# Bfloat16 scratch in an FFT convolution, and a second buffer for the combine weights of an expert layer

### Which function is being tuned?

```python
xn = _layernorm(x)                       # x: (8, 4096, 1024)
# convolution branch
k_f = rfft(kern, n=2*L); u_f = rfft(xn, n=2*L, axis=1)
y = irfft(u_f * k_f.T[None], n=2*L, axis=1)[:, :L, :]
y = gelu(y + xn * D)
a, g = split(y @ W_out + b_out, 2, axis=-1)
conv = a * sigmoid(g)
# expert branch: combine (t, e) holds the 2 chosen weights of 16
h1 = einsum('td,edi->tei', xf, We1) + be1
h3 = einsum('td,edi->tei', xf, We3) + be3
yo = einsum('tei,eid->ted', silu(h1) * h3, We2) + be2
ffn = einsum('te,ted->td', combine, yo) + silu(xf @ ws1 + bs1) * (xf @ ws3 + bs3) @ ws2 + bs2
return x + conv + ffn
```

### Which lines change?

In p3 the two scratch tiles of the complex multiplications become bfloat16. In p6 the combine weights get two buffers and two semaphores; the loads for tiles 0 and 1 are issued at the start, and the load for tile `ts+2` is issued in block `ts`, after the expert loads of tile `ts+1` and the load of `abuf`, ahead of the store of `mtile`.

```diff
-        tw1 = S3("p3_tw1", [128, 512])
-        tw2 = S3("p3_tw2", [128, 512])
+        tw1 = S3("p3_tw1", [128, 512], BF16)
+        tw2 = S3("p3_tw2", [128, 512], BF16)
...
-        cmb6 = S6("p6_cmb", [128, 4096], BF16)
+        cmb6 = [S6(f"p6_cmb{j}", [128, 4096], BF16) for j in range(2)]
...
-        scm6 = cx.newsem("p6cm")
+        scm6 = [cx.newsem(f"p6cm{j}") for j in range(2)]
...
         def cm6load(g, ts):
-            if ts >= 1:
-                g.wait_ge(cv.h, prod_cv(ts - 1, 15))
+            if ts >= 2:
+                g.wait_ge(cv.h, prod_cv(ts - 2, 15))
             src = ap(D["dCMBT"], ts * 256, [(0, 128), (L, 16), (1, 256)])
-            g.dma_start(out=ap(cmb6, 0, [(4096, 128), (256, 16), (1, 256)]),
-                        in_=src).then_inc(scm6.h, 16)
-            scm6.val += 16
+            g.dma_start(out=ap(cmb6[ts % 2], 0, [(4096, 128), (256, 16), (1, 256)]),
+                        in_=src).then_inc(scm6[ts % 2].h, 16)
+            scm6[ts % 2].val += 16
...
             cm6load(g, 0)
+            cm6load(g, 1)
             she_load(g, 0)
...
-                        v.wait_ge(scm6.h, 16 * (ts + 1))
+                        v.wait_ge(scm6[ts % 2].h, 16 * (ts // 2 + 1))
...
-                        cmv = ap(cmb6, e * 256, [(4096, 128), (0, 4), (1, 256)])
+                        cmv = ap(cmb6[ts % 2], e * 256, [(4096, 128), (0, 4), (1, 256)])
...
                 if ts + 1 < NTS:
-                    cm6load(g, ts + 1)
                     she_load(g, ts + 1)
                 if ts + 2 < NTS:
                     abuf_load(g, ts + 2)
+                    cm6load(g, ts + 2)
                 g.wait_ge(cv.h, evac_cv(ts))
                 dst = ap(D["dM"], ts * 256, [(L, 128), (128 * L, 8), (1, 256)])
```

### Where does the old version spend its time?

The page is one execution under the profiler, slowest core; times in us unless marked ns, Lnnn a source line. Parts: engine busy times, 40 slices in busy tenths (PEclk is TensorE's granted clock), DMA queues, the critical chain, the costliest instruction groups (busy, mean ns, idle before and its releaser), DMA issues.

```text
span 11527.9 us, 92713 instructions; the slowest of 8 cores (11457.3 to 11527.9 us)
## 1 busy us (share of the span) xinstructions
PE 4926.8 (43%) x26752; PEld 2740.6 (24%) x26752; DVE 4930.9 (43%) x9126; ACT 2338.3 (20%) x3389; POOL 2228.3 (19%) x3656
## 2 busy tenths in 40 slices
PE   0002655666556666664222222222333555445442
PEld 0001222222222222222111111111113443334331
DVE  6245333443334433333666666664432333223222
ACT  1022333333333333332222222221110000000000
POOL 1001232332323222222111111110011111111110
PEclk9999777777777776665555555555666777777776
DMA  4400222222222222111000000001035444554457
GB/s 135 100 14 23 55 51 50 63 56 55 58 50 56 56 53 58 50 42 33 20 21 21 21 20 21 20 20 38 26 56 79 72 73 68 69 68 76 66 67 174
DMA packets 471658, 620.67 MB, mean 54 GB/s; under 512 B 285073, under 2 KB 330513, under 8 KB 470114
## 3 DMA queue, kind: packets, MB, share of 16 engines
q0 software_dynamic: 223152, 513.42, 22.0%
q1 hardware_dynamic: 144034, 75.11, 2.7%
q10 hardware_dynamic: 103968, 26.22, 1.4%
HBM read 389.99 MB, written 259.13 MB: 56 GB/s over the span
## 4 chain that ended last, share of the span: by engine, by line
PE 32%; DVE 28%; DMA 16%; ACT 9%; issue 7%; POOL 4%; another core or an unknown queue 1%; DVEq 1%; ACTq 1%; SPq 0%; POOLq 0%
DMA p_h<-dH 9%; PE PS L1363 9%; PE PS L1368 8%; PE PS L1549 7%; POOL dKLOC L920 3%; DVE p_h L1567 3%; PE PS L538 2%; PE PS L1259 2%; DMA dKLOC<-p_xbuf 2%; DMA dH<-p_h 2%; ACT L1074 1%; ACT L548 1%; PE PS L1028 1%; DVEq L187 1%
## 5 line engine op out<-in xcount | busy, mean ns | idle before, releaser
L1549 PE MATMUL PS<-p_h,p_w 128*128 128x256 bf16 x8192 | 1156.7, 314 | 1180.7 <-DVE p_h L1573 1180.7
L1549 PEld LDWEIGHTS PS<-p_h,p_w 128*128 128x128 bf16 x8192 | 912.0, 112 | 1425.6 <-issue 1213.5
L1363 PE MATMUL PS<-xnF,p_w 128*128 128x512 bf16 x4608 | 1199.9, 408 | 91.7 <-ACT p_h L1391 91.7
L1567 DVE SCALAR_TENSOR_TENSOR p_h<-p_h,sb_be_t,p_s 128x256 bf16<-128x256 bf16 x1024 | 495.8, 484 | 1619.8 <-DMA p_h<-dH 1535.6
L1368 PE MATMUL PS<-xnF,p_w 128*128 128x512 bf16 x4608 | 1146.2, 394 | 0.0
L561 DVE TENSOR_TENSOR p_tw<-p_gbuf,s_t1r 128x512 bf16<-128x512 bf16 x128 | 54.4, 425 | 2098.9 <-ACT p_gbuf L549 2098.9
L920 POOL DMA_DIRECT2D dKLOC<-p_xbuf x1024 | 599.2, 763 | 1614.3 <-ACT p_xbuf L552 1600.6
L1054 PE MATMUL PS<-s_i1a,p_ybuf 128*128 128x256 bf16 x512 | 208.2, 407 | 1418.8 <-DVE p_ybuf L1126 1418.8
L1499 POOL DMA_DIRECT2D p_s<-dS x272 | 206.2, 758 | 2277.4 <-PE PS L1549 2277.4
L1363 PEld LDWEIGHTS PS<-xnF,p_w 128*128 128x128 bf16 x4608 | 476.1, 103 | 708.1 <-issue 315.8
L538 PE MATMUL PS<-p_grb,s_s2wr 128*128 128x256 bf16 x256 | 74.9, 395 | 1318.0 <-DVE p_gib L566 1283.0
(11 more groups left out here) (282 smaller groups left out, 9111.3 us busy)
## 6 DMA issues: line engine op xcount, KB each, us to landing
dS<-p_s POOLq DMA_DIRECT2D x576, 128.0 KB, 2.3
dH<-p_h POOLq DMA_DIRECT2D x576, 128.0 KB, 2.5
p_s<-dS POOLq DMA_DIRECT2D x256, 256.0 KB, 3.4
p_h<-dH POOLq DMA_DIRECT2D x256, 256.0 KB, 3.5
p_w<-we POOLq DMA_DIRECT2D x48, 1024.0 KB, 16.8
p_x<-x SPq DMA_DIRECT2D x64, 512.0 KB, 6.2
dKLOC<-p_xbuf POOLq DMA_DIRECT2D x1024, 32.0 KB, 2.0
p_k<-dKLOC POOLq DMA_DIRECT2D x512, 64.0 KB, 2.3
```

Of the source, the lines that this page charges most:

```text
L1363: ins = t.matmul(b1, w1b[u % 2][:, dc * 512 + ic * 128: dc * 512 + ic * 128 + 128], cx.xnF[:, dc * L + ts * 512: dc * L + ts * 512 + 512], ...
L1549: ins = t.matmul(og, wsrc[:, ic * H + dc * 128: ic * H + dc * 128 + 128], buf[:, ic * 256:ic * 256 + 256], start=False, stop=(e == 16 and ...
L1567: vw(); vo(v.scalar_tensor_tensor(hstr[e % 2][:, sl], hstr[e % 2][:, sl], bcol[:, 0:1], sstr[e % 2][:, sl], ALU.add, ALU.mult))
```

### How long did it take before?

| what | value |
|---|---|
| time, median of 3 | 11526.87 us |
| the profiled execution's own time | 11529.43 us |
| its span (slowest core) | 11527.9 us |
| spans of the 8 cores | 11457.3 to 11527.9 us |
| PE busy | 4926.8 us (43%) |
| DVE busy | 4930.9 us (43%) |
| ACT busy | 2338.3 us (20%) |
| POOL busy | 2228.3 us (19%) |
| p3: first start to last start of DVE line L1137 and L1107 | 5321.3 (L1107) to 7820.3 us (L1137) |
| in 6000 to 7000 us (p3) | DVE busy 637.52, PE 282.99, PEclk 0.55 |
| in 9000 to 10000 us (p6) | PE busy 504.73, DVE 302.66, PEclk 0.75 |

### What was predicted before the run?

The prediction took waits to set the end of both stages: vector operations plus one fixed idle per iteration in p3, the combine-weight load in p6. 11527 - 613 + 54 = 10968 us, given as 10965 us, range 10890 to 11035 us.

### What happened to the run time?

Change in run time: -5.8%.

The kernel became faster. The ratio of the changed kernel to the kernel before is 0.9415, 95% interval 0.9357 to 0.9474. Applied to the 11526.87 us of before that is 10853 us (10786 to 10921 us). The median of ten runs was 10915.11 us. It includes runs in which the cores of one die showed a lower granted clock and which the ratio leaves out, and so do the medians of the experiments. The forecast was 10965 us with a range of 10890 to 11035 us: the direction was right, and by the ratio the gain was larger than the range allowed, though the interval still reaches into the range.

A forecast was written before the change was run, and what follows sets the result against it.

The forecast's parts named there:

- The convolution: Convolution stage p3: 18 operations per iteration fall from 692 to 426 ns, 4.79 us per iteration, 613 us in 128.
- The strongest rival: In p3 another chain, such as the channel loads, keeps the old period: nothing gained, 11581 us; no separate chance given.
- The start of the expert stage and its first boundary: Expert stage p6: a second load at the start costs 55 us, the first boundary gets back 36 us: +19 us.
- The step that the next tile's loads wait behind the combine-weight load: At p6 tile ends, input loads still queue behind it; if they no longer waited, about 10430 us, 6 in 100.
- The remaining 14 boundaries: Later p6 tile boundaries: the 4.60 us eviction moves behind the stall, about 2.5 us exposed, 14 times: +35 us.
- the stall remains: At p6 tile ends the load for tile ts+2 is issued at the same moment, so its 55.4 us still delay work.

### Why was the prediction right and where it was wrong?

The main cause of the measured outcome is the bfloat16 scratch of the convolution stage: changed alone it gave a ratio of 0.9335 (0.9216 to 0.9454), against 0.9415 (0.9357 to 0.9474) for both edits, and the stage took 1886.7 us, down from 2499.0 us. The lowest runs say the same with less spread: 11455.78 us before, 10830.75 us with the scratch alone, 10789.23 us with both. The reason that the time came out below the forecast's range lies in the main in the expert stage, forecast to lose 54 us: it took 2877.1 us in the mean of the eight cores instead of 2947.9 us. Below, a boundary is the time from the last expert's multiplication of a tile to the first of the next tile, and the stall is the part of it in which the vector engine waits behind the combine-weight load (1 MB, the same 8 KB for each of 128 partitions).

- The convolution, right. The forecast was 613 us off the path, because the vector engine idles once per iteration only, on work that the edit leaves alone. The trace shows 612.2 us less, the operation at 425 instead of 692 ns, and the idle time at 676.7 us instead of 677.0 us. The strongest rival, another chain taking over at the old period, did not appear.
- The start of the expert stage and its first boundary, right in sum by luck. The forecast was 55 us lost to a second combine-weight load and 36 us back, +19 us; core 2 shows 42.6 us lost and 24.5 us back, +18.1 us. Each term was some 12 us too large, and the two errors cancel.
- The step that the next tile's loads wait behind the combine-weight load, right. With that load reading as many distinct pieces of another tensor it landed in 9.7 us, the boundaries fell from 46.4 us (the mean of the whole change) to 19.0 us, and the kernel took 10275.4 us. The second buffer alone does not help, since the load is still issued at the end of a tile.
- The remaining 14 boundaries, wrong. The step was "the stall remains", at a load of 55.4 us, plus 2.5 us each for the eviction that moves behind it: +35 us. Measured was 52.3 to 46.5 us per boundary on core 2, -81 us. Both terms missed, in opposite directions. In the mean of these boundaries on the eight cores, the load took 44.7 us instead of 55.1 us, and from its landing to the next multiplication passed 6.7 us instead of 2.3 us, so that 4.4 us of the eviction were exposed.
- The length of the load is no constant. It goes with whether the neighbouring core of the pair runs its own at the same time: boundaries of 54 to 56 us at offsets of 2 to 6 us, 34 to 38 us at 26 to 33 us. With the load ahead of the store of the finished tile in the queue the pairs began 4 to 11 us apart and ended 8 to 33 us apart, in three profiled executions (eleven of twelve pairs drifted, one stayed at 8 us). With the store ahead they began 4 to 14 us apart and ended within 7 us, in four of four, one of them the changed kernel with only these two swapped (53.9 us per boundary). The Trainium skill, page "HBM Reference", section "Specifications (TRN2)", says that the two cores of a pair share the bandwidth of one HBM domain. The coupling of pairs agrees with that sharing. But in the kernel before core 2 moved 23 GB/s during the stall, with its DMA engines busy for 93% of it, where the last fortieth of the same execution shows 174 GB/s, so it isn't the domain's bandwidth that ran out. What exactly a repeated read contends for, and why the order of the queue changes how the pairs drift, no run here shows.
- What this was worth in time is smaller than it looks. The metric is the slowest core. In the profile of the whole change cores 0 and 1, furthest apart, finished at 10667.6 and 10629.5 us, but cores 2 to 7 at 10770.0 to 10808.3 us; with the convolution edit alone all finished within 10798.4 to 10829.2 us. The expert-stage edit alone gave 0.9844 (0.9725 to 0.9962). Beside the other edit its gain is within the uncertainty of the ratios; the lowest runs put it at 42 us (10830.75 to 10789.23 us), and at 50 us against the changed kernel with load and store swapped (10838.96 us).
- The rest of the difference between the forecast and the trace, about 44 us on core 2, lies outside the boundaries: 14.2 us before the convolution, 13.7 us after it, about 16 us in the tiles and at the end. The stretch before the convolution differed by 86 us on this core between the kernel before and the one with the scratch alone, with the same code in it, so nothing is read into these.

So the failed step is the +35 us for the 14 boundaries, within it the load of 55.4 us carried over as a constant. Measured were -81 us on core 2, and these 116 us alone take the sum of 10968 us to 10852 us, below the range.

### What carries over to other kernels?

A row that shows a constant duration for a transfer is the duration under the traffic of that run: look at the other cores' traces before you carry it over, above all where cores run in step (here 55.1 us in the mean became 44.7 us). Where an engine's idle time between its operations ends on one fixed chain per iteration, shorter operations come off the end one for one, as 612.2 of 613 us did here. Before a wait is hidden by another buffer, ask when the load can then be issued and what is queued behind it: here the load that repeats its source was the cost (55.4 us against 9.7 us for distinct pieces of another tensor), not the lack of a buffer.

### What did the runs show of the hardware that was not expected?

- A load of 1 MB in pieces of 512 B to 128 partitions took 9.7 us when each piece was read once, and 39 to 57 us (medians of the cores) when 16 pieces were each read 128 times; the shortest such landing, on core 0 of the whole change with its neighbour out of step, was 29.6 us. The DMA engines were busy for 93% of such a stall while they moved 23 GB/s.
- The cores of a pair slow each other in this load, as read from the relation of the two over seven profiles (a correlation of -0.95; no run set the offset by itself): offset and boundary add up to 55 to 68 us, 60.7 us in the mean, in all pairs at boundaries 2 to 15. In step a load took about twice the 29.6 us of the shortest.
- The order of a 1 MB load and a 0.5 MB store in one queue went with how far two cores drifted: after 16 tiles the pairs were 8 to 33 us apart with the load first (three profiles) and 0.4 to 6.3 us with the store first (four profiles).
- A tensor-tensor operation of 128x512 took 692 ns with float32 in the output alone or in the inputs alone, and 425 ns with all in bfloat16.
